# Windowed attention and feed-forward: half of the score matmuls move behind the output projection, and the transposes of the attention output behind the first half

## The chip, the cores and the metric

The kernel runs on the 8 cores of one Trainium2 chip. Each core takes 2 of the 16 sequences, 8192 tokens, and the cores exchange nothing. The metric is the device time of the slowest core in microseconds.

## The reference

Each token attends to its own window of 128 tokens and to the one before, with 16 heads of 64; then comes a layer norm, a feed-forward with a rank-32 correction, and a second layer norm.

```python
q = x @ Wq + bq;  k = x @ Wk + bk;  v = x @ Wv + bv        # x: 16 x 4096 x 1024, f32
dots = einsum('bwie,bwje->bwij', bq, bk) * d ** (-0.5)     # bk: window w-1 and w, 256 keys
dots = where(causal_mask | pad_mask, mask_value, dots)
out = einsum('bwij,bwje->bwie', softmax(dots), bv)
x = layernorm(x + out @ Wo + bo)
x = layernorm(x + (x @ W.T + b) + (x @ V_r) @ C.T)
```

## The kernel before

A core works through 64 windows of 128 tokens (`NW`), in an order that the program writes out by hand: the loop `for gi in range(NW + 2)` of L615 emits the instructions of each engine, and each engine runs its own queue in that order. One step of the loop holds the attention of window gi, the output projection and first layer norm of window gi - 1, and the feed-forward and second layer norm of window gi - 2. Four windows make a group: in its first step (`wt_ == 0`) the projections Q, K and V of all four are computed (L648, L671), in its second (`wt_ == 1`) the next group's x is loaded, cast on POOL (L598) and transposed by DMA (L605). A sequence has 32 windows; the first one of a sequence (`first`) has no window before it, so its scores are half as many.

The stages of a step on TensorE, in order: `post_A1(gi - 1)` transposes the attention output `ao` into bank u1 (L377), which VectorE copies to `aofm` (L383); `post_X(gi - 2)` transposes `x2b` into bank u0 (L408), copied to `x2fm` (L414); the projections, if any; the scores (L712) for 8 values of g, two heads each, into the four banks `ps[g % 4]`, each followed by an exponential on ScalarE (L733; L727 in a first window) that writes `ep`; `post_XR(gi - 2)` (L426) computes the 32 correction rows into bank `ps[0]`, so it waits for the last exponential that reads that bank; `post_A2(gi - 1)` (L394), the output projection, 16 matmuls of 512 columns into p0 and p1; the row sums of the exponentials (L769), which wait until VectorE has multiplied all of `ep` by the causal mask in one instruction (L750), and this waits for all eight exponentials; `post_CORR(gi - 2)` (L475), which starts the accumulation of the feed-forward in p0 and p1 once `post_B1` on VectorE (L454) has read A2's result there; the attention matmuls (L813) into u0 and u1; `post_C1(gi - 2)` (L488), 16 matmuls of 512 columns.

VectorE has between these: the copies, the mask, the reciprocal of the sums (L777), the additions of `post_B1` (L454), the small operations of the layer norm (`_ln`, L537 to L566), the division by the sums that writes `ao` (L829), and the additions of `post_C2` (L514). ScalarE has the eight exponentials, then the layer norm of gi - 1 (L544, L559, L563, L572, L581), then that of gi - 2 (with L581 writing `outb`). All that a step issues on ScalarE stands behind the last layer norm of the step before. POOL adds the biases (`pre_B` L441, `pre_C2` L499) and stores the output (L526).

`Res` keeps for each buffer who wrote and who read it last, and turns this into semaphore waits at the place where an instruction is emitted. So a wait follows from the order in which the program is written: whoever writes bank s0 after XR waits for XR's reader.

Of the kernel before, what the change touches and what calls it, by code (L numbers as in the profile page):

```python
# [10 lines left out]
AF = mybir.ActivationFunctionType  # L11
# [10 lines left out]
W = 128  # L22
# [4 lines left out]
PHASE = int(os.environ.get("ATH_PHASE", "9"))  # L27
SUB = int(os.environ.get("ATH_SUB", "9"))
# [75 lines left out]
def build_program(n_windows=64):  # L104
    assert n_windows % STW == 0
    NW = n_windows
# [20 lines left out]
    kb = KB()  # L127
# [28 lines left out]
    qfm = S("qfm", [128, NCH, STW * W], BF16)  # L156
    kfm = S("kfm", [128, NCH, STW * W], BF16)
    kprev = S("kprev", [128, NCH, W], BF16)
    v_sb = S("v_sb", [128, STW, D], BF16)
    vprev = S("vprev", [128, D], BF16)  # L160
    ep = S("ep", [128, 8, 512], BF16)
# [16 lines left out]
    ps = [P(f"ps{i}", [128, 512], F32) for i in range(4)]  # L178
# [15 lines left out]
    R = {name: Res() for name in  # L194
         ["xb0", "xb1", "xb2", "xb3", "xfm", "qfm", "kfm", "kprev", "v",
          "vprev", "ao", "aofm", "r16", "y1", "y2",
          "x2_0", "x2_1", "x2b_0", "x2b_1", "x2fm_0", "x2fm_1", "xr",
          "u0", "u1", "p0", "p1", "stgA", "stgB", "stgC",
          "cols1", "cols2", "ident", "m01", "ones"]}
# [8 lines left out]
    with ctx:  # L208
# [4 lines left out]
            waits=[t], inc="gp")  # L213
# [5 lines left out]
            waits=[t], inc="gp")  # L219
# [36 lines left out]
        for oc in range(NCH):  # L256
            buf, res = stg[i % 2]
            tok = kb.emit("sy", lambda e, s=wf_h[oc * 128:(oc + 1) * 128, :], b=buf:
                          e.dma_start(out=b[:], in_=s), waits=res.wr(),
                          inc=f"di{i % 2}", n=16)  # L260
            res.did_wr(tok)
            tok = kb.emit("ve", lambda e, b=buf: e.tensor_copy(out=xb[:, 0, :], in_=b[:]),
                          waits=res.rd() + R["xb0"].wr(), inc="ve")
# [3 lines left out]
            fns = [  # L267
                (lambda e, ci=ci, pb=p0bf: e.transpose(
                    pb[0:128, ci * 128:(ci + 1) * 128],
                    xb[:, 0, ci * 128:(ci + 1) * 128], ident[:]))  # L270
                for ci in range(NCH)]
            tok = kb.group("pe", fns,
                           waits=R["xb0"].rd() + R["ident"].rd() + R["p0"].wr(),
                           inc="pe")
            R["xb0"].did_rd(tok)
            R["p0"].did_wr(tok)
            tok = kb.emit("ac", lambda e, oc=oc, pb=p0bf: e.activation(
                wt[:, :, oc * 128:(oc + 1) * 128],
                pb[0:128, 0:1024].rearrange("p (c f) -> p c f", c=NCH), AF.Copy),
                waits=R["p0"].rd(), inc="ac")  # L280
# [3 lines left out]
        for oc in range(NCH):  # L284
            buf, res = stg[i % 2]
            tok = kb.emit("sy", lambda e, s=cm_h[oc * 128:(oc + 1) * 128, :], b=buf:
                          e.dma_start(out=b[:, 0:32], in_=s), waits=res.wr(),
                          inc=f"di{i % 2}", n=16)
            res.did_wr(tok)
            tok = kb.emit("ve", lambda e, b=buf: e.tensor_copy(  # L290
                out=xb[:, 0, 0:32], in_=b[:, 0:32]),
                waits=res.rd() + R["xb0"].wr(), inc="ve")
# [3 lines left out]
            tok = kb.emit("pe", lambda e, pb=p1bf: e.transpose(  # L296
                pb[0:32, 0:128], xb[:, 0, 0:32], ident[:]),
                waits=R["xb0"].rd() + R["ident"].rd() + R["p1"].wr(), inc="pe")
            R["xb0"].did_rd(tok)
            R["p1"].did_wr(tok)  # L300
            tok = kb.emit("ac", lambda e, oc=oc, pb=p1bf: e.activation(
                ct[:, oc * 128:(oc + 1) * 128], pb[0:32, 0:128], AF.Copy),
                waits=R["p1"].rd(), inc="ac")
# [3 lines left out]
        for src_h, dst in [(bq_h, bqc), (bk_h, bkc), (bv_h, bvc)]:  # L307
            for c in range(NCH):
                tok = kb.emit("sy", lambda e, s=src_h[c * 128:(c + 1) * 128], d=dst, c_=c:
                              e.dma_start(out=d[:, c_:c_ + 1],  # L310
                                          in_=s.rearrange("(p o) -> p o", o=1)),
                              inc="dc", n=16)
                w_toks.append(tok)
        tok = kb.emit("sy", lambda e: e.dma_start(out=bo_row, in_=bo_h.rearrange("(o f) -> o f", o=1)), inc="dc", n=16)
# [57 lines left out]
        def head_slice(buf, h, fr):  # L372
            return buf[64 * (h % 2):64 * (h % 2) + 64, h // 2, fr]

        def post_A1(gi):
            u1bf = u1[:].bitcast(BF16)
            fns = [(lambda e, c=c: e.transpose(  # L377
                u1bf[0:128, c * 128:(c + 1) * 128],
                ao[:, c * 128:(c + 1) * 128], ident[:])) for c in range(NCH)]
            tok = kb.group("pe", fns, waits=R["ao"].rd() + R["u1"].wr(), inc="pe")  # L380
            R["ao"].did_rd(tok)
            R["u1"].did_wr(tok)
            tok = kb.emit("ve", lambda e: e.tensor_copy(  # L383
                out=aofm[:], in_=u1bf[0:128, 0:1024].rearrange(
                    "p (c f) -> p c f", c=NCH)),
                waits=R["u1"].rd() + R["aofm"].wr(), inc="ve")
            R["u1"].did_rd(tok)
            R["aofm"].did_wr(tok)

        def post_A2(gi):  # L390
            for half in range(2):
                bank = p0 if half == 0 else p1
                bres = R["p0"] if half == 0 else R["p1"]
                fns = [(lambda e, ci=ci, b=bank, h=half: e.matmul(  # L394
                    b[:], aofm[:, ci, :], wo[:, ci, h * 512:(h + 1) * 512],
                    start=(ci == 0), stop=(ci == NCH - 1))) for ci in range(NCH)]
                tok = kb.group("pe", fns,
                               waits=R["aofm"].rd() + bres.wr(),
                               inc="pe")
                R["aofm"].did_rd(tok)  # L400
                bres.did_wr(tok)
# [213 lines left out]
        for gi in (range(NW + 2) if PHASE >= 1 else []):  # L615
# [3 lines left out]
            first = (gi % WPS == 0)  # L619

            if gi - 1 >= 0 and gi - 1 < NW and PHASE >= 4:
                post_A1(gi - 1)
                pre_B(gi - 1)
            if gi - 2 >= 0 and PHASE >= 4:
                post_X(gi - 2)
# [65 lines left out]
                load_x(st + 1)  # L691
                cast_xb(st + 1)

            for g in (range(8) if att and PHASE >= 2 else []):
                bank, bres = ps[g % 4], R[f"s{g % 4}"]
                fns = []
                for hh in range(2):
                    h = g + 8 * hh
                    q_sl = head_slice(qfm, h, slice(wt_ * W, (wt_ + 1) * W))
                    jts = [] if first else [0]  # L700
                    jts.append(1)
                    for jt in jts:
                        if jt == 0:
                            if wt_ == 0:
                                k_sl = head_slice(kprev, h, slice(0, W))
                            else:
                                k_sl = head_slice(kfm, h, slice((wt_ - 1) * W, wt_ * W))
                        else:
                            k_sl = head_slice(kfm, h, slice(wt_ * W, (wt_ + 1) * W))
                        reg = (2 * hh + jt) * 128  # L710
                        fns.append(lambda e, b=bank, r=reg, ks=k_sl, qs=q_sl:
                                   e.matmul(b[:, r:r + 128], ks, qs,  # L712
                                            start=True, stop=True))
                w_ = (bres.wr() + R["qfm"].rd()
                      + (R["kprev"].rd() if (wt_ == 0 and not first) else [])
                      + R["kfm"].rd())
                tok = kb.group("pe", fns, waits=w_, inc="pe")
                bres.did_wr(tok)
                R["qfm"].did_rd(tok)
                R["kfm"].did_rd(tok)  # L720
                if wt_ == 0 and not first:
                    R["kprev"].did_rd(tok)
                eres = R[f"ep{g}"]
                if SUB < 1:
                    continue
                if first:
                    tok = kb.emit("ac", lambda e, b=bank, g=g: e.activation(  # L727
                        ep[:, g, :].rearrange("p (hh x) -> p hh x", hh=2)[:, :, 128:256],
                        b[:].rearrange("p (hh x) -> p hh x", hh=2)[:, :, 128:256],
                        AF.Exp, scale=0.125),  # L730
                        waits=bres.rd() + eres.wr(), inc="ac")
                else:
                    tok = kb.emit("ac", lambda e, b=bank, g=g: e.activation(  # L733
                        ep[:, g, :], b[:], AF.Exp, scale=0.125),
                        waits=bres.rd() + eres.wr(), inc="ac")
                bres.did_rd(tok)
                eres.did_wr(tok)

            if gi - 2 >= 0 and PHASE >= 4:
                post_XR(gi - 2)  # L740
            if gi - 1 >= 0 and gi - 1 < NW and PHASE >= 4:
                post_A2(gi - 1)

            if att and PHASE >= 3 and SUB >= 2:
                ep_cur = ep[:].rearrange("p g (hhjt x) -> p (g hhjt) x",
# [169 lines left out]
```

How the kernel before makes its waits and increments, by code:

```python
        def run(engine_obj, eng_name):  # L849
            for fn, ws, inc_sem, inc_n in kb.ops[eng_name]:
                for sname, val in ws:
                    engine_obj.wait_ge(sems[sname], val)
                inst = fn(engine_obj)
                if inc_sem:
                    inst.then_inc(sems[inc_sem], inc_n)
```

## Time and profile before

| | us |
|---|---|
| two runs of the kernel | 2406.72 and 2600.86 |
| their median | 2503.79 |
| the profiled execution | 2405.85 |
| its span on the slowest core (core 6) | 2404.3 |
| spans of the 8 cores | 2395.8 to 2404.3 |
| mean granted TensorE clock of the 8 cores | 0.848 to 0.850 of full speed |

The profile is one execution on the slowest core. "Start" counts from the start of its span. Of a merged row the busy time runs from the first start to the last end; ends of matmuls are modelled, so two stages that follow without a gap overlap a little in the rows. The span exceeds no core's by more than 0.4%, so one core can be read for all.

### The profile page before, as it was taken

The numbers are of one execution on the slowest core, as the hardware profiler recorded it, in microseconds if no ns is written. First come the engines' busy times: TensorE is split into PE (matmuls) and PEld (weight loads), VectorE is DVE, ScalarE is ACT, GpSimd is POOL, SyncE is SP. The second block draws the span as 40 slices with busy tenths as digits, with TensorE's granted clock in tenths as the row PEclk, the third lists the DMA queues.
The fourth block names the chain that finished last, engine by engine and source line by source line (L and its number), as shares of the span: only waits on it lengthen the run. The fifth ranks groups of instructions, "written<-read, shape, count | busy, mean of one in ns | idle before, by whom it ended". The sixth has DMA issues, their size and how long they took to land.

```text
span 2404.3 us, 37359 instructions; the slowest of 8 cores (2395.8 to 2404.3 us)
## 1 busy us (share of the span) xinstructions
PE 1791.1 (74%) x12924; PEld 904.9 (38%) x12924; DVE 804.2 (33%) x1902; ACT 855.4 (36%) x1381; POOL 420.0 (17%) x297
## 2 busy tenths in 40 slices
PE   0117697887879797887879787887969788787975
PEld 0003343443434343443444343444434344343432
DVE  1112333423233433423333333423333342423332
ACT  2200424344342524334242424334252424434253
POOL 0010112112021212112031211211131211202112
PEclk9978697888979797888979798887979788897977
DMA  6521111101011111101111110101111110101000
GB/s 192 159 49 42 27 45 31 58 16 55 29 36 44 36 54 30 60 14 41 36 45 44 34 55 24 66 12 35 44 45 44 32 58 16 58 25 36 9 19 35
DMA packets 111294, 107.60 MB, mean 45 GB/s; under 512 B 89602, under 2 KB 89602, under 8 KB 111108
## 3 DMA queue, kind: packets, MB, share of 16 engines
q1 hardware_dynamic: 101892, 71.66, 10.6%
q0 software_dynamic: 9216, 33.56, 3.5%
q8 instruction: 105, 1.72, 0.3%
q14 instruction: 81, 0.66, 0.1%
HBM read 54.81 MB, written 33.55 MB: 37 GB/s over the span
## 4 chain that ended last, share of the span: by engine, by line
PE 60%; ACT 16%; DVE 11%; issue 5%; DMA 5%; SPq 2%; ACTq 1%; DVEq 1%; POOL 0%; POOLq 0%
PE p L648 18%; PE p L394 14%; PE p L488 10%; PE p L671 9%; ACT ep L733 8%; DVE y L454 4%; ACT aofm L544 3%; PE u L813 2%; PE ps L426 2%; ACT outb L581 2%; PE u L769 2%; DVE y L514 2%; SPq L605 2%; DVE ao L829 1%; PE p L475 1%
## 5 line engine op out<-in xcount | busy, mean ns | idle before, releaser
L544 ACT ACTIVATE aofm<-y 128x1024 bf16<-128x1024 f32 x128 | 135.3, 1057 | 590.4 <-DVE y L454 438.2
L712 PE MATMUL ps<-qfm,kfm 64*128 64x128 bf16 x1792 | 172.1, 253 | 224.2 <-ACT ep L733 220.3
L394 PE MATMUL p<-wo,aofm 128*128 128x512 bf16 x1024 | 335.5, 501 | 0.0
L526 POOL DMA_DIRECT2D out<-outb x64 | 36.7, 573 | 1691.1 <-DVE x2fm L414 1634.2
L733 ACT ACTIVATE ep<-ps 128x512 bf16<-128x512 f32 x496 | 296.2, 597 | 83.6 <-PE ps L712 8.4
L488 PE MATMUL p<-wt,x2fm 128*128 128x512 bf16 x1024 | 310.5, 471 | 0.0
L681 ACT CAST v_sb<-p 128x512 bf16<-128x512 f32 x128 | 75.0, 586 | 637.2 <-PE p L671 635.7
L648 PE MATMUL p<-xfm,wq 128*128 128x512 bf16 x1024 | 228.8, 382 | 63.7 <-DMA xfm<-xb 36.7
L671 PE MATMUL p<-wv,xfm 128*128 128x512 bf16 x1024 | 223.6, 379 | 0.0
L648 PE MATMUL p<-xfm,wk 128*128 128x512 bf16 x1024 | 223.6, 379 | 0.0
L712 PEld LDWEIGHTS ps<-qfm,kfm 64*128 64x128 bf16 x1792 | 106.8, 107 | 272.8 <-issue 268.0
L394 PEld LDWEIGHTS p<-wo,aofm 128*128 128x128 bf16 x1024 | 120.3, 123 | 195.2 <-issue 147.2
L432 DVE CAST xr<-ps 32x128 bf16<-32x128 f32 x64 | 17.8, 279 | 494.6 <-PE ps L426 494.6
L488 PEld LDWEIGHTS p<-wt,x2fm 128*128 128x128 bf16 x1024 | 115.7, 117 | 166.4 <-issue 105.4
L648 PEld LDWEIGHTS p<-xfm,wq 128*128 128x128 bf16 x1024 | 99.1, 98 | 186.8 <-issue 74.9
L441 POOL TENSOR_TENSOR y<-x_sb,bcomb_bc 128x1024 f32<-128x1024 f32 x64 | 136.5, 2132 | 63.6 <-ACT x L581 59.0
L671 PEld LDWEIGHTS p<-wv,xfm 128*128 128x128 bf16 x1024 | 100.3, 98 | 120.7
L648 PEld LDWEIGHTS p<-xfm,wk 128*128 128x128 bf16 x1024 | 100.2, 98 | 120.8
L658 DVE TENSOR_SCALAR qfm<-p,bqc 128x512 bf16<-128x512 f32 x128 | 96.1, 751 | 144.2 <-PE p L648 138.6
L499 POOL TENSOR_TENSOR y<-x,bffn_bc 128x1024 f32<-128x1024 f32 x64 | 135.8, 2122 | 12.9 <-POOL y L441 12.9
L658 DVE TENSOR_SCALAR kfm<-p,bkc 128x512 bf16<-128x512 f32 x128 | 96.2, 751 | 124.9 <-PE p L648 124.9
L475 PE MATMUL p<-ct,xr 32*128 32x512 bf16 x128 | 54.6, 428 | 110.5 <-DVE y L454 110.0
(81 smaller groups left out, 1722.5 us busy)
## 6 DMA issues: line engine op xcount, KB each, us to landing
x_sb<-x SPq DMA_DIRECT2D x16, 2048.0 KB, 8.8
out<-outb POOLq DMA_DIRECT2D x64, 512.0 KB, 3.0
xfm<-xb SPq DMA_TRANSPOSE x512, 2.3
y<-Wq SPq DMA_DIRECT2D x8, 512.0 KB, 4.0
y<-Wk SPq DMA_DIRECT2D x8, 512.0 KB, 4.2
y<-Wv SPq DMA_DIRECT2D x8, 512.0 KB, 4.2
y<-Wo SPq DMA_DIRECT2D x8, 512.0 KB, 4.2
y<-Wf SPq DMA_DIRECT2D x8, 512.0 KB, 4.5
```

The lines of the kernel that those rows point to most:

```text
L394: fns = [(lambda e, ci=ci, b=bank, h=half: e.matmul(b[:], aofm[:, ci, :], wo[:, ci, h * 512:(h + 1) * 512], start=(ci == 0), stop=(ci == N ...
L441: tok = kb.emit("gp", lambda e, w_=wt_, p_=par: e.tensor_tensor(out=y1[:], in0=x_sb[:, p_, w_, :], in1=bcomb_bc[:], op=ALU.add), waits=R[" ...
L454: e.scalar_tensor_tensor(out=y1[:, h * 512:(h + 1) * 512], in0=b[:], scalar=1.0, in1=y1[:, h * 512:(h + 1) * 512], op0=ALU.mult, op1=ALU.a ...
L475: tok = kb.emit("pe", lambda e, b=bank, h=half: e.matmul(b[:], xr[:], ct[:, h * 512:(h + 1) * 512], start=True, stop=False), waits=R["xr"] ...
L488: fns = [(lambda e, ci=ci, b=bank, h=half, pw=pw: e.matmul(b[:], x2fm[:, pw, ci, :], wt[:, ci, h * 512:(h + 1) * 512], start=False, stop=( ...
L499: tok = kb.emit("gp", lambda e, pw=pw: e.tensor_tensor(out=y2[:], in0=x2[:, pw, :], in1=bffn_bc[:], op=ALU.add), waits=R["y2"].wr() + R[f" ...
L544: tok = kb.emit("ac", lambda e: e.activation(aofm[:].rearrange("p c f -> p (c f)"), ybuf[:], AF.Square, accum_out=cols[:, C_VAR:C_VAR + 1] ...
L648: fns = [(lambda e, ci=ci, b=bank, co=co, wm=wmat: e.matmul(b[:], wm[:, ci, co * 128:(co + 1) * 128], xfm[:, ci, :], start=(ci == 0), stop ...
L658: e.tensor_scalar(out=d[:, co, :], in0=b[:], scalar1=bi[:, co:co + 1], scalar2=None, op0=ALU.add),
L671: fns = [(lambda e, ci=ci, b=bank, tc=tc, h=half: e.matmul(b[:], xfm[:, ci, tc * W:(tc + 1) * W], wv[:, ci, h * 512:(h + 1) * 512], start= ...
L712: e.matmul(b[:, r:r + 128], ks, qs, start=True, stop=True))
L733: tok = kb.emit("ac", lambda e, b=bank, g=g: e.activation(ep[:, g, :], b[:], AF.Exp, scale=0.125), waits=bres.rd() + eres.wr(), inc="ac")
```

## The change

The instructions stay the same. On TensorE `post_A1(gi - 1)` moves from the head of the step to behind the scores of g = 0 to 3; `post_XR(gi - 2)` and `post_A2(gi - 1)` then follow, and the scores of g = 4 to 7 come behind them. The scores' loop becomes a function that is called twice. With `post_A1` its VectorE copy moves behind that of `post_X`. The step then reads X, projections, scores 0 to 3, A1, XR, A2, scores 4 to 7, sums, CORR, attention, C1.

```diff
             if gi - 1 >= 0 and gi - 1 < NW and PHASE >= 4:
-                post_A1(gi - 1)
                 pre_B(gi - 1)
             if gi - 2 >= 0 and PHASE >= 4:
                 post_X(gi - 2)
@@
-            for g in (range(8) if att and PHASE >= 2 else []):
-                bank, bres = ps[g % 4], R[f"s{g % 4}"]
...
+            def scores_half(lo, hi):
+              for g in range(lo, hi):
+                  bank, bres = ps[g % 4], R[f"s{g % 4}"]
...
+            if att and PHASE >= 2:
+                scores_half(0, 4)
+            if gi - 1 >= 0 and gi - 1 < NW and PHASE >= 4:
+                post_A1(gi - 1)
             if gi - 2 >= 0 and PHASE >= 4:
                 post_XR(gi - 2)
             if gi - 1 >= 0 and gi - 1 < NW and PHASE >= 4:
                 post_A2(gi - 1)
+            if att and PHASE >= 2:
+                scores_half(4, 8)
```

## Rows read from the trace of the kernel before

**Rows 1.** The page: busy time of TensorE, share of the span, instructions.

```profile
PE 1791.1 (74%) x12924; PEld 904.9 (38%) x12924; DVE 804.2 (33%) x1902; ACT 855.4 (36%) x1381; POOL 420.0 (17%) x297
```

**Rows 2.** Waits, whole span: who waited for whom, total us, times, longest.

```profile
PE ps L712 <- ACT ep L733: 249.8, 248, 5.0
...
PE p L475 <- DVE y L454: 110.0, 125, 1.7
...
DVE ep L750 <- ACT ep L733: 60.6, 62, 6.1
...
DVE aofm L383 <- DVE cols L566: 11.1, 62, 0.5
```

**Rows 3.** Time line of window gi = 38: start, us, engine, line, operation.

```profile
1495.36 0.61 PE L377 MATMUL u<-ident,ao 128*128 128x128 bf16 x8
...
1495.81 0.61 PE L408 MATMUL u<-ident,x2b 128*128 128x128 bf16 x8
...
1498.99 1.24 ACT L581 ACTIVATE outb<-y,cols 128x1024 f32<-128x1024 f32 x1 [0.47 <-DVE cols L566]
...
1500.37 5.81 ACT L733 ACTIVATE ep<-ps 128x512 bf16<-128x512 f32 x8
...
1501.12 0.58 PE L712 MATMUL ps<-qfm,kfm 64*128 64x128 bf16 x4 [4.13 <-ACT ep L733]
...
1504.09 1.01 PE L426 MATMUL ps<-x2fm,vr 128*32 128x128 bf16 x8 [0.16 <-ACT ep L733]
...
1505.04 4.83 PE L394 MATMUL p<-wo,aofm 128*128 128x512 bf16 x16
...
1506.28 1.23 DVE L750 TENSOR_TENSOR ep<-ep,m 128x2048 bf16<-128x2048 bf16 x1 [0.80 <-ACT ep L733]
...
1509.71 0.94 PE L769 MATMUL u<-ones_c,ep 128*128 128x1 bf16 x32
...
1512.03 0.37 PE L475 MATMUL p<-ct,xr 32*128 32x512 bf16 x1 [1.38 <-DVE y L454]
...
1513.14 1.11 PE L813 MATMUL u<-v_sb,ep 128*128 128x64 bf16 x32
...
1514.08 5.30 PE L488 MATMUL p<-wt,x2fm 128*128 128x512 bf16 x16
```

**Rows 4.** Stretches of gi = 38: busy us by engine; PEclk is TensorE's clock.

```profile
1496.50:1500.30 3.80, 0.49 (x16) 0.31 (x12) 1.55 (x7) 2.81 (x5) 0.00 (x0) 1.00 0.13 26
...
1505.40:1507.40 2.00, 2.00 (x6) 0.76 (x5) 1.21 (x2) 0.63 (x2) 0.43 (x1) 0.50 0.09 17
```

**Rows 5.** Time line of an opening window, gi = 4, TensorE.

```profile
360.31 0.21 PE L712 MATMUL ps<-qfm,kprev 64*128 64x128 bf16 x1 [1.00 <-ACT ep L733]
...
363.29 0.61 PE L426 MATMUL ps<-x2fm,vr 128*32 128x128 bf16 x8 [0.36 <-ACT ep L733]
...
363.82 5.31 PE L394 MATMUL p<-wo,aofm 128*128 128x512 bf16 x16
...
373.28 3.62 PE L488 MATMUL p<-wt,x2fm 128*128 128x512 bf16 x16
```

**Rows 6.** Time line of a second window, gi = 29, TensorE.

```profile
1205.83 5.94 PE L394 MATMUL p<-wo,aofm 128*128 128x512 bf16 x16
...
1213.94 0.58 PE L475 MATMUL p<-ct,xr 32*128 32x512 bf16 x1 [1.39 <-DVE y L454]
...
1215.25 1.89 PE L813 MATMUL u<-v_sb,ep 128*128 128x64 bf16 x32
1216.95 5.51 PE L488 MATMUL p<-wt,x2fm 128*128 128x512 bf16 x16
```

**Rows 7.** Time line of gi = 64, the step without scores, TensorE.

```profile
2367.65 1.01 PE L426 MATMUL ps<-x2fm,vr 128*32 128x128 bf16 x8 [4.29 <-DVE x2fm L414]
2368.59 4.84 PE L394 MATMUL p<-wo,aofm 128*128 128x512 bf16 x16
```

**Rows 8.** The line of the mask: times, ns min/median/max.

```profile
L750 DVE TENSOR_TENSOR ep<-ep,m x64: 1224/1226/1920, 244.0 to 2349.3; 128x2048 bf16<-128x2048 bf16 x64
```

More of the change, by code:

```diff
@@ L692, in build_program @@
                 cast_xb(st + 1)
-            for g in (range(8) if att and PHASE >= 2 else []):
-                bank, bres = ps[g % 4], R[f"s{g % 4}"]
[L696 to L737, printed above, removed]
@@ new lines, in scores_half @@
+            def scores_half(lo, hi):
+              for g in range(lo, hi):
+                  bank, bres = ps[g % 4], R[f"s{g % 4}"]
+                  fns = []
+                  for hh in range(2):
+                      h = g + 8 * hh
+                      q_sl = head_slice(qfm, h, slice(wt_ * W, (wt_ + 1) * W))
+                      jts = [] if first else [0]
+                      jts.append(1)
+                      for jt in jts:
+                          if jt == 0:
+                              if wt_ == 0:
+                                  k_sl = head_slice(kprev, h, slice(0, W))
+                              else:
+                                  k_sl = head_slice(kfm, h, slice((wt_ - 1) * W, wt_ * W))
+                          else:
+                              k_sl = head_slice(kfm, h, slice(wt_ * W, (wt_ + 1) * W))
+                          reg = (2 * hh + jt) * 128
+                          fns.append(lambda e, b=bank, r=reg, ks=k_sl, qs=q_sl:
+                                     e.matmul(b[:, r:r + 128], ks, qs,
+                                              start=True, stop=True))
+                  w_ = (bres.wr() + R["qfm"].rd()
+                        + (R["kprev"].rd() if (wt_ == 0 and not first) else [])
+                        + R["kfm"].rd())
+                  tok = kb.group("pe", fns, waits=w_, inc="pe")
+                  bres.did_wr(tok)
+                  R["qfm"].did_rd(tok)
+                  R["kfm"].did_rd(tok)
+                  if wt_ == 0 and not first:
+                      R["kprev"].did_rd(tok)
+                  eres = R[f"ep{g}"]
+                  if SUB < 1:
+                      continue
+                  if first:
+                      tok = kb.emit("ac", lambda e, b=bank, g=g: e.activation(
+                          ep[:, g, :].rearrange("p (hh x) -> p hh x", hh=2)[:, :, 128:256],
+                          b[:].rearrange("p (hh x) -> p hh x", hh=2)[:, :, 128:256],
+                          AF.Exp, scale=0.125),
+                          waits=bres.rd() + eres.wr(), inc="ac")
+                  else:
+                      tok = kb.emit("ac", lambda e, b=bank, g=g: e.activation(
+                          ep[:, g, :], b[:], AF.Exp, scale=0.125),
+                          waits=bres.rd() + eres.wr(), inc="ac")
+                  bres.did_rd(tok)
+                  eres.did_wr(tok)
```

## The prediction

> **What bounds the kernel now.** I read the page first: TensorE is busy for 74% of the span [rows 1], more than twice as long as any other engine. So it leads, but it is not full, and the question is what it waits for. The table of waits answers: the largest wait in the steady part is that of the score matmuls of L712 for the exponentials of L733, 249.8 us in 248 waits, then 110.0 us in which the correction matmuls of L475 wait for VectorE [rows 2]. The change touches the first.
>
> Next I read the time line of one ordinary window, gi = 38 [rows 3]. TensorE does eight transposes of `ao` (A1) at 1495.36, eight of `x2b` (X), the first 16 score matmuls, and then nothing for 4.13 us. The four score banks are full, and ScalarE can't empty them yet: its queue still holds the second layer norm of an older window, whose last piece writes `outb` (L581) at 1498.99. The first exponential starts at 1500.37; I call this moment E. The eight follow at a pace of 0.745 us (5.81 us in all) and each frees one bank: scores 4 to 7 start at E + 0.75 and then 0.745 us apart, the rank-32 matmuls (XR, L426) at 1504.09 = E + 3.72, the output projection (A2, L394) at 1505.04 and the row sums (L769) at 1509.71. The last exponentials and the mask (L750, from 1506.28 for 1.23 us) lie beneath A2: when A2 is done, the sums start at once. That cover is what the reader is to see. After the sums come the reciprocal, two additions that empty p0 and p1, the two CORR matmuls (first at 1512.03), the attention matmuls (L813, 1513.14) and the feed-forward (C1, L488, 1514.08).
>
> A view by stretches gives TensorE's clock [rows 4]: 1.00 (2.4 GHz) into the idle stretch, 0.50 (1.2 GHz) after it, well into A2. The 16 matmuls of C1 take 3.62 us where the clock is up, in an opening window [rows 5], and 5.30 in gi = 38. A whole stage at the lower level would be 16 x 512 columns at 1.2 GHz, 6.83 us and 0.2 for the last one's end.
>
> Four windows make a group. An opening window (gi a multiple of 4) has the projections of all four ahead of its scores [rows 5]; 15 of them have a predecessor. The second window of a group meets a lower clock in attention [rows 6] (15 with all stages). The third and fourth are like gi = 38 (32 in all).
>
> **The change, part by part.** No instruction is added or removed. A1, XR, A2 and scores 4 to 7 change places on TensorE, and on VectorE the copy to `x2fm` now stands ahead of that to `aofm`. ScalarE's, POOL's and SP's queues keep their order, and so do their DMAs.
>
> (a) *A1 behind the first scores.* Its 0.45 us (1495.36 to X, at 1495.81) are the same either way. In an ordinary window they stay inside the idle stretch. In an opening window they leave the stretch ahead of the projections and fall where TensorE sits idle for 1.00 us before 360.31 [rows 5]: -0.45 us. The copies to `aofm` and `x2fm` wait for VectorE's layer norm as now (L383 for L566 in 62 of 64 [rows 2]), and the later of them, 0.69 us each, is done by about E + 0.5, before A2 wants it.
>
> (b) *XR needs one exponential, not five.* It may start when bank s0 is read, where score group 4 starts now: E + 0.75 for E + 3.72, a gain of 2.97 us. In an opening window 360.31 for 363.29, 2.98 us.
>
> (c) *A2.* The same 16 matmuls, but at which clock? The nearest row is the window gi = 64, which has no scores: 4.29 us idle, XR, and A2 right behind it in 4.84 us [rows 7]. The worst of now are the second windows with 5.94 [rows 6]. I take 5.36, between the two: +0.53 over the 4.83 of third and fourth windows, -0.58 in second ones. In an opening window dense work runs right up to A2; there I take 3.62 for 5.31: -1.69.
>
> (d) *Scores 4 to 7 behind A2.* This is the bill. Exponentials 4 to 7, the mask and the sums follow one upon the other, with the rest of the window behind the sums. From A2's end: four score matmuls 0.50 (0.58 at the lower clock [rows 3], less at the upper, and a hand-over of 0.1); four exponentials 3 x 0.745 + 0.60 = 2.83; 0.13 to the mask; mask 1.23; 0.11 to the sums. Together 4.80 us where there was none; the cover of before, A2, now lies ahead of them. In second windows POOL's casts run beside the mask, which then takes up to 1.92 [rows 8]; I add half of the difference, 0.3. VectorE's L454 stands behind the mask in its queue, so CORR, attention and C1 are late by the same.
> The Trainium skill (TensorE: Matmul & The Clock Gate, on what overlaps in packed matmuls) says that matmuls start and end strictly in program order, only weight loads being pulled ahead. By that rule the 4.80 us can't be filled by work behind the sums, and the loss stands as in my sum. The trace agrees: every stage of gi = 38 starts in the order of the code.
>
> (e) *The clock behind the new gap.* It holds about 4.2 us without a matmul, then the sums and the 1.38 us before CORR. The clock fell after the 4.13 us stretch of gi = 38, so I expect the lower level from CORR on in all 62 windows, as second windows have it now: CORR's start to attention 1.31 (for 1.11), attention to C1 1.70 (for 0.94), C1 5.51 (for 5.30, in opening windows for 3.62) [rows 3, 5, 6].
> The Trainium skill (TensorE: Matmul & The Clock Gate, Part 1) says that the lower clock is the default and that only activity lifts it. That rule speaks against this change, which puts one more rest into each window; by it (e) is a loss, as taken.
>
> Sum for a third or fourth window: -2.97 + 0.53 + 4.80 + 0.20 + 0.76 + 0.21 = +3.53. For a second: -2.97 - 0.58 + 5.10 = +1.55. For an opening one: -0.45 - 2.98 - 1.69 + 4.80 + 0.20 + 0.76 + 1.89 = +2.53. Total 32 x 3.53 + 15 x 1.55 + 15 x 2.53 = 113 + 23 + 38 = 174 us. The first window has only scores to reorder, the last two have none: nothing. Against the profiled execution, 2405.85 us, that makes 2580 us. The two runs shown are 2406.72 and 2600.86 with a median of 2503.79; the traced execution is like the first of them, and my number is on that scale.
>
> **Rivals.** *The gap is paid but doesn't lower the clock* for CORR, attention and C1. Then 62 x (0.20 + 0.76) and C1 at 3.62 for 5.51, 62 x 1.89, fall away: 177 us, so 2403 us, no change. For it: the sums run in the midst of the rest. Against: a rest of the same length ahead of E lowers the clock now. *The denser burst keeps the clock up through both rests*, A2 included: then A2 is 3.62 for 5.36 in the 47 later windows too, 82 us less: 2321 us, faster by 3.5%. It decides where both rests leave the clock at 1.00; rows 4 and 7 speak against it. *Both bursts fall badly against the clock*: A2 and C1 at the lower level to the end, 7.0 each: 47 x 1.64 + 62 x 1.49 = 169 us more, 2749 us. For it: A2 of second windows comes near (5.94). Against: no row shows a whole stage so.
>
> **How the numbers follow.** Forecast 0.82, first rival 0.07, second 0.02, third (the half of the way, beyond 2670) 0.09. Range: low end with A2 at 4.66 (0.7 less in the 47, a little under gi = 64's: -33) and C1 at 4.56, halfway to 3.62 (62 x 0.95: -59): 2488. High end with A2 and C1 at 6.26, just over halfway to 7.0: 47 x 0.90 + 62 x 0.75 = 89, 2669. Some 2%, or 50 us, is what a measurement of this kernel can tell from no change. Slower by more (beyond 2454): 0.90; within 2%: 0.07; faster: 0.03.
>
> **What would show it.** XR should start at E + 0.75; the wait of L712 for L733 should shrink to next to nothing but for rests that now end in XR; a gap of some 4 us should stand before L769, ended by the mask; the mask's wait for L733, 60.6 us now [rows 2], should grow by about 62 x 2.8 = 174; L813 should start 1.7 us before C1. I am wrong if the sums start closer than 4 us to A2's end, if L813 stays at 0.94, or if C1 drops toward 3.62.

## The result

The changed kernel takes 2566.31 us at the median of 11 runs, against 2580 forecast. Its ratio to the kernel before is 1.062, with a 95% interval of 1.057 to 1.066: slower by 6%. Both medians of the two kernels contain some disturbed executions; the ratio is of undisturbed ones, and the profiled executions, 2563.85 and 2405.85 us, are such.

The page of the changed kernel, TensorE's and the other engines' busy time:

```profile
span 2562.2 us, 37216 instructions; the slowest of 8 cores (2549.9 to 2562.2 us)
...
PE 1737.9 (68%) x12733; PEld 888.3 (35%) x12924; DVE 795.3 (31%) x1902; ACT 855.1 (33%) x1381; POOL 408.6 (16%) x297
```

Against [rows 1] no engine works more: the 158 us by which the span grew are idle time. (The page counts 191 matmul records fewer, while the 12924 weight loads are complete. The missing ones are single first matmuls, mostly of A2 and C1, so a row of 15 stands below where 16 ran; I then take the start from the weight load, PEld.)

The waits of the changed kernel, whole span:

```profile
DVE ep L756 <- ACT ep L733: 516.7, 62, 9.2
...
PE u L775 <- DVE ep L756: 264.6, 64, 4.4
...
PE ps L426 <- ACT ep L733: 191.7, 60, 4.4
...
PE p L475 <- DVE y L454: 100.3, 125, 1.7
```

The largest wait of [rows 2], 249.8 us of the scores for the exponentials, is gone. In its place stand two: XR (L426) for the first exponential, 191.7 us, which is the idle stretch ahead of E under a new name, and the sums (now L775) for the mask (now L756), 264.6 us in 64 waits, 4.1 us each. The second has no counterpart in the kernel before but for 3 us in one window.

The same window gi = 38 as in [rows 3], time line of the changed kernel:

```profile
1585.67 0.61 PE L408 MATMUL u<-ident,x2b 128*128 128x128 bf16 x8
...
1590.68 2.83 ACT L733 ACTIVATE ep<-ps 128x512 bf16<-128x512 f32 x4
...
1591.43 1.01 PE L426 MATMUL ps<-x2fm,vr 128*32 128x128 bf16 x8 [4.03 <-ACT ep L733]
...
1592.37 0.13 PEld L394 LDWEIGHTS p<-wo,aofm 128*128 128x128 bf16 x2 [0.20 <-issue]
...
1598.29 0.64 PE L712 MATMUL ps<-qfm,kfm 64*128 64x128 bf16 x16
1598.78 2.83 ACT L733 ACTIVATE ep<-ps 128x512 bf16<-128x512 f32 x4 [5.27 <-PE ps L712]
1601.71 1.23 DVE L756 TENSOR_TENSOR ep<-ep,m 128x2048 bf16<-128x2048 bf16 x1 [8.89 <-ACT ep L733]
...
1603.08 0.94 PE L775 MATMUL u<-ones_c,ep 128*128 128x1 bf16 x32 [4.16 <-DVE ep L756]
...
1605.41 0.58 PE L475 MATMUL p<-ct,xr 32*128 32x512 bf16 x1 [1.39 <-DVE y L454]
...
1606.72 1.89 PE L819 MATMUL u<-v_sb,ep 128*128 128x64 bf16 x32
...
1608.37 0.19 PEld L488 LDWEIGHTS p<-wt,x2fm 128*128 128x128 bf16 x2
...
1613.06 0.61 PE L408 MATMUL u<-ident,x2b 128*128 128x128 bf16 x8
```

E is 1590.68. ScalarE's eight exponentials have become four and four with 5.27 us between them, which is A2; the second four, the mask and the sums then follow with nothing on TensorE beside them. From the start of scores 4 to 7 to the sums it is 4.79 us.

The clock of that window, in stretches (busy us by engine, then PEclk, DMA share, GB/s):

```profile
1592.40:1597.00 4.60, 4.27 (x11) 1.61 (x12) 0.28 (x1) 0.97 (x2) 3.54 (x2) 0.50 0.41 127
1598.90:1603.00 4.10, 0.03 (x2) 0.00 (x0) 1.23 (x1) 2.27 (x4) 0.00 (x0) 1.00 0.15 32
1605.40:1608.40 3.00, 2.77 (x34) 1.86 (x35) 1.34 (x7) 1.65 (x4) 0.00 (x0) 0.50 0.14 29
```

The new gap is entered at 1.00 and left at 0.50: CORR and the attention run at the lower level.

### The profile page after: what moved, and what is told of

It reads as the page before. It is cut to its first block, busy times and chain, and to the rows that moved or that the text cites. A ratio compares the mean times of both kernels' runs of the same rounds, so it can differ in the third digit from the quotient of the medians.

```text
span 2562.2 us, 37216 instructions; the slowest of 8 cores (2549.9 to 2562.2 us)
## 1 busy us (share of the span) xinstructions
PE 1737.9 (68%) x12733; PEld 888.3 (35%) x12924; DVE 795.3 (31%) x1902; ACT 855.1 (33%) x1381; POOL 408.6 (16%) x297
## 4 chain that ended last, share of the span: by engine, by line
PE 60%; ACT 15%; DVE 12%; issue 6%; DMA 4%; SPq 2%; ACTq 1%; DVEq 0%; POOL 0%; POOLq 0%
PE p L647 15%; PE p L394 13%; PE p L488 11%; PE p L670 9%; ACT ep L733 7%; PE u L819 4%; DVE y L454 4%; DVE ep L756 3%; ACT aofm L544 3%; PE u L775 2%; ACT outb L581 2%; PE ps L426 2%; DVE y L514 2%; SPq L605 1%; PE p L475 1%
## 5 line engine op out<-in xcount | busy, mean ns | idle before, releaser
L394 PE MATMUL p<-wo,aofm 128*128 128x512 bf16 x960 | 324.9, 510 | 17.9 <-issue 15.3
L488 PE MATMUL p<-wt,x2fm 128*128 128x512 bf16 x961 | 286.9, 463 | 13.8 <-issue 13.7
L756 DVE TENSOR_TENSOR ep<-ep,m 128x2048 bf16<-128x2048 bf16 x64 | 78.4, 1225 | 540.3 <-ACT ep L733 516.7
L775 PE MATMUL u<-ones_c,ep 128*128 128x1 bf16 x2016 | 60.1, 164 | 264.6 <-DVE ep L756 264.6
L426 PE MATMUL ps<-x2fm,vr 128*32 128x128 bf16 x512 | 58.3, 284 | 199.8 <-ACT ep L733 191.7
L775 PEld LDWEIGHTS u<-ones_c,ep 128*128 128x128 bf16 x2016 | 56.4, 98 | 273.9 <-issue 273.9
L475 PE MATMUL p<-ct,xr 32*128 32x512 bf16 x128 | 73.7, 577 | 100.8 <-DVE y L454 100.3
```

The costliest lines, as they stand in the source:

```text
L394: fns = [(lambda e, ci=ci, b=bank, h=half: e.matmul(b[:], aofm[:, ci, :], wo[:, ci, h * 512:(h + 1) * 512], start=(ci == 0), stop=(ci == N ...
L426: fns = [(lambda e, ci=ci, pw=pw, bi=bi: e.matmul(ps[bi][0:32, 128:256], vr[:, ci, :], x2fm[:, pw, ci, :], start=(ci == 0), stop=(ci == NC ...
L488: fns = [(lambda e, ci=ci, b=bank, h=half, pw=pw: e.matmul(b[:], x2fm[:, pw, ci, :], wt[:, ci, h * 512:(h + 1) * 512], start=False, stop=( ...
L756: tok = kb.emit("ve", lambda e, epc=ep_cur: e.tensor_tensor(out=epc, in0=epc, in1=m01[:].unsqueeze(1).broadcast_to([128, 16, 128]), op=ALU ...
L775: e.matmul(u0[:, h:h + 1], ep[:, g, r:r + 128], ones_c[:], start=st, stop=sp))
```

## The experiments

The theory: what costs is the chain from the last four exponentials to the sums, since the order leaves no matmul beside it, and the lower clock behind the gap; what is won is the start of XR and A2. The rivals: the move of A1 or of XR itself costs; the clock alone costs; VectorE is the bound. The edits are shown as the order of the calls, shortened. Times are set against the kernel before on the same chip, 2403.6 to 2408.3 us at the median.

**One part at a time.** Only A1 moved (`a1_moved`):

```diff
 scores_half(0, 4)
 post_A1(gi - 1)
-post_XR(gi - 2)
-post_A2(gi - 1)
 scores_half(4, 8)
+post_XR(gi - 2)
+post_A2(gi - 1)
```

> Of the change only the move of A1: scores 0 to 3, A1, scores 4 to 7, XR, A2. My theory (the loss is the uncovered chain exponentials 4 to 7, mask, sums, with the clock behind it): this step costs nothing and wins 0.45 us in each of 15 opening windows, 2395 to 2405 us, no change that can be measured. Rival (the swapped copies on VectorE or the later A1 hold up A2): a good part of the +160 us shows here, above 2440.

Measured: 2358.84 us, ratio 0.979 (0.977 to 0.981). The rival is refuted, but so is the size of mine: 48 us are won where I expected 7. The next run asks why. It differs in that opening windows keep A1 at the head of the step (`a1_ordinary_only`):

```diff
+if wt_ == 0: post_A1(gi - 1)   # head of the step
 post_X(gi - 2)
 ...
 scores_half(0, 4)
-post_A1(gi - 1)
+if wt_ != 0: post_A1(gi - 1)
 scores_half(4, 8)
```

> As a1_moved, but in opening windows A1 stays at the head of the step; only in the others it is behind scores 0 to 3. Theory C (a1_moved won 48 us although only 0.45 us moved in 15 windows, because the shorter opening window makes the clock rise at a better place in the three that follow): without the 0.45 us the gain is gone, 2395 to 2406 us. Rival D (A1's new place, or the swapped copies, helps in the ordinary windows themselves): 2355 us, as a1_moved.

Measured: 2404.98 us, ratio 0.999 (0.998 to 1.000). All 48 us hang on A1's place in 15 opening windows. The work is the same in both, so I read a second window, gi = 29, of `a1_moved`, TensorE's time line:

```profile
1183.36 4.38 PE L394 MATMUL p<-wo,aofm 128*128 128x512 bf16 x15 [0.33 <-issue]
...
1191.01 1.11 PE L819 MATMUL u<-v_sb,ep 128*128 128x64 bf16 x32
1192.17 5.09 PE L488 MATMUL p<-wt,x2fm 128*128 128x512 bf16 x15
```

and the same window of `a1_ordinary_only`:

```profile
1212.12 1.89 PE L821 MATMUL u<-v_sb,ep 128*128 128x64 bf16 x32
1214.23 5.10 PE L488 MATMUL p<-wt,x2fm 128*128 128x512 bf16 x15 [0.22 <-issue]
```

The attention stands at 1.89 us as in [rows 6] where A1 is at the head, and at 1.11 where it is not. Over the whole trace, the second windows average 24.02 us in `a1_moved` and 25.78 in the other (from one window's transposes of `x2b` to the next's), and the mean granted clock is 0.867 against 0.850. That is 26 of the 46 us between the two runs; some 13 are A1's own (below), and the rest lies in third windows (24.04 for 24.40) and in gi = 32 (58.52 for 61.56). In the other opening windows levels only change places: from A2 to the sums it is 3.38 us on average for 4.91, and from C1 to the next window 4.83 for 3.27. So with a shift of less than 1 us in the opening window most of the following windows run at another level. That the clock is how it comes about rests on these rows; what decides the moment of its rise was not varied by itself.

A smaller part I had overlooked is in the opening windows themselves. The changed order also takes the copy to `aofm` (0.69 us) out of VectorE's queue ahead of the first bias addition of Q, which the third group of projection matmuls waits for. The kernel before, gi = 40:

```profile
1548.62 0.75 DVE L658 TENSOR_SCALAR qfm<-p,bqc 128x512 bf16<-128x512 f32 x1 [0.17 <-DVE x2fm L414]
...
1549.51 2.75 PE L648 MATMUL p<-xfm,wq 128*128 128x512 bf16 x12 [1.77 <-DVE qfm L658]
```

and the changed kernel, gi = 36:

```profile
1498.14 0.75 DVE L657 TENSOR_SCALAR qfm<-p,bqc 128x512 bf16<-128x512 f32 x1 [0.18 <-DVE x2fm L414]
...
1499.04 3.18 PE L647 MATMUL p<-xfm,wq 128*128 128x512 bf16 x13 [1.35 <-DVE qfm L657]
```

TensorE's wait is 1.35 for 1.77 us: A1's move wins 0.45 + 0.42 = 0.87 us in an opening window, not 0.45.

The other part alone, the changed kernel with A1 back at the head of each step (`after_a1_head`):

```diff
+post_A1(gi - 1)                # head of the step
 post_X(gi - 2)
 ...
 scores_half(0, 4)
-post_A1(gi - 1)
 post_XR(gi - 2)
 post_A2(gi - 1)
 scores_half(4, 8)
```

> The changed kernel with A1 back at the head of the step: XR and A2 ahead of scores 4 to 7 is all that is changed. Arrangement alone: 0.45 us more in each of 15 opening windows than the changed kernel, 2573 us. If the clock answers here too as it did in a1_moved (48 us for 0.45 us moved): 2573 to 2620 us. If A1's new place is itself a part of the loss: below 2560 us.

Measured: 2562.93 us, ratio 1.065 (1.063 to 1.067), against 2566.31 of the changed kernel, measured at another time. The whole loss is that of XR and A2 ahead of scores 4 to 7. The run meets none of my three cases (2573, up to 2620, below 2560): A1's 0.87 us in 15 windows don't show on top of it. Its mean clock is 0.838 where the changed kernel has 0.829, which may be what offsets them; no run shows it.

**XR ahead of scores 4 to 7, A2 behind them** (`xr_early`, and `xr_only` with A1 at the head):

```diff
 scores_half(0, 4)
 post_A1(gi - 1)
 post_XR(gi - 2)
-post_A2(gi - 1)
 scores_half(4, 8)
+post_A2(gi - 1)
```

> A1 and XR behind scores 0 to 3, but scores 4 to 7 again ahead of A2. My theory: XR starts at E + 0.75, bank s0 is free again when its copy has been read (about E + 2.2), scores 4 to 7 are done by about E + 4.2, in time for exponentials that would come at E + 2.98 and later; the mask is not late and A2 starts at E + 4.3 to 4.7 as before: 2380 to 2420 us. Rival (XR ahead of scores 4 is what costs, through bank s0): above 2460.

> As xr_early, but A1 stays at the head of the step as in the kernel before. If the two gains add (48 us of a1_moved within the 138 us of xr_early): 2315 us. If XR's place ahead of scores 4 to 7 brings it all (A2 starts 0.8 us sooner and at a better moment of the clock): 2270 to 2285 us. If neither works without the other: 2380 or more.

Measured: 2267.64 us, ratio 0.942 (0.940 to 0.944), and 2302.83 us, ratio 0.957 (0.956 to 0.959). The rival, that XR's place costs, is refuted: it is a large gain. The changed kernel and `xr_early` differ in one exchange, A2 with scores 4 to 7, and stand 299 us apart. For the first I had expected 2380 us at the least, 110 too much; of the second's cases none fits well, it lies between the sum of the two gains and XR's alone. Window gi = 42 of `xr_early`, TensorE:

```profile
1547.61 1.01 PE L426 MATMUL ps<-x2fm,vr 128*32 128x128 bf16 x8 [4.33 <-ACT ep L733]
1549.15 1.27 PE L712 MATMUL ps<-qfm,kfm 64*128 64x128 bf16 x16 [0.53 <-DVE xr L432]
1550.35 4.74 PE L394 MATMUL p<-wo,aofm 128*128 128x512 bf16 x16
1554.93 0.94 PE L775 MATMUL u<-ones_c,ep 128*128 128x1 bf16 x32
```

While XR and its copy run, ScalarE frees the other banks, so scores 4 to 7 come in one run of 1.27 us instead of four at ScalarE's pace. A2 starts at 1550.35, 2.74 us after XR, where it stood 3.92 us after XR's possible start (E + 4.67 less E + 0.75) in [rows 3]; and the mask is still covered, since the sums follow A2 at once. From E to A2 it is 1.2 us less in an ordinary window and 1.0 in an opening one, some 70 us in all, and A1's move adds 13. The remaining 55 or so of the 138 I put down to the clock, 0.882 in the mean against 0.848; no run takes that part by itself.

**The mask taken away**, in the changed kernel and in the one before:

```diff
-if att and PHASE >= 3 and SUB >= 2:
+if att and PHASE >= 3 and SUB >= 99:
     ...  # ep = ep * m01
```

> The changed kernel without the causal mask (the multiplication on VectorE and with it the masking are left out). My theory: the mask stands uncovered in each window, so the sums come 1.23 + 0.13 us sooner, 62 x 1.36 = 84 us less: about 2480 us, 2460 to 2500. Rival (the loss is the clock's alone, the chain is covered elsewhere): 2550 or more.

> The kernel before without the causal mask. My theory: the mask lies beneath A2 there, so this is worth nothing: 2395 to 2406 us. Rival (VectorE's work sets the time in either kernel): 2320 or so, as much as in the changed one.

Measured: 2459.1 us, ratio 1.021 (1.018 to 1.023), and 2401.53 us, ratio 0.998 (0.997 to 0.999). Without the mask the changed kernel loses 107 us, the kernel before 6. So the instruction stands in the open in the one and lies beneath A2 in the other, and VectorE's load is not the bound. From scores 4 to the sums it is 3.46 us on average in ordinary windows for 4.79, that is 1.33 less, where 1.36 was expected; 62 times that is 82 us. The other 25, which put the run just below the range expected, come with a higher clock (0.842 for 0.829); that they come from it is not shown apart. Time line of one such window, TensorE, changed kernel without the mask:

```profile
1675.86 0.64 PE L712 MATMUL ps<-qfm,kfm 64*128 64x128 bf16 x16
1679.32 0.95 PE L775 MATMUL u<-ones_c,ep 128*128 128x1 bf16 x32 [2.82 <-ACT ep L733]
```

**Half of A2 ahead of scores 4 to 7** (`a2_split`):

```diff
-post_A2(gi - 1)
+post_A2(gi - 1, (0,))
 scores_half(4, 8)
+post_A2(gi - 1, (1,))
```

> The changed kernel with A2 cut in two: its first 8 matmuls ahead of scores 4 to 7, its last 8 behind them, beneath the exponentials. My theory (what counts is when exponential 4 can start): it starts about 3.4 us earlier than in the changed kernel, the sums stand at about E + 9.9 for E + 9.3 in the kernel before and E + 11.9 in the changed one; in opening windows they come 1.6 us earlier than before: 2400 us, 2340 to 2450. Rival (each matmul of A2 moved ahead costs its share, cover or not): half of the loss, 2486 us.

Measured: 2414.05 us, ratio 1.004 (1.003 to 1.006), near the 2400 I expected. The rival's number, 2486, is off, but its idea isn't refuted, since both numbers count from the kernel before, where XR starts late. The run to set beside this one is `xr_early`, which differs from it in the place of these 8 matmuls alone: with 0, 8 and 16 matmuls of A2 ahead of scores 4 to 7 the time is 2267.64, 2414.05 and 2566.31 us. The first half costs 146 us and the second 152; the kernel before is matched because XR's early start pays for the first.

The traces show how. In ordinary windows the mask is done 0.79 us ahead of the sums on average in `xr_early` (2.17 in the kernel before), but 0.12 in `a2_split` and in the changed kernel: with half of A2 moved the cover is already too short, and the sums wait for the mask. The attention, in `xr_early` mostly at the upper level (0.95 us to C1), is at the lower in every ordinary window of `a2_split` (1.65). The time line of gi = 37, where the wait for the mask is 2.22 us for 4.16:

```profile
1478.30 3.59 PE L394 MATMUL p<-wo,aofm 128*128 128x512 bf16 x8
1481.83 1.04 PE L712 MATMUL ps<-qfm,kfm 64*128 64x128 bf16 x16
1482.81 1.91 PE L394 MATMUL p<-wo,aofm 128*128 128x512 bf16 x8
1486.93 0.94 PE L777 MATMUL u<-ones_c,ep 128*128 128x1 bf16 x32 [2.22 <-DVE ep L758]
```

**The clock, by added work.** Sixteen matmuls of no use, in the new gap (`after_fill`, into bank u1) and in the stretch ahead of E of the kernel before (`before_fill`, into bank p0):

```diff
 scores_half(4, 8)              # after_fill; before_fill: behind scores_half(0, 4)
+if att and 2 <= gi:
+    for c in range(16):
+        matmul(u1, wq[:, c % NCH, 0:128], wo[:, c % NCH, 0:512])
```

> The changed kernel with 16 matmuls of 512 columns on constant weights, written to bank u1 and thrown away, in the 4.2 us between scores 4 to 7 and the sums (from step 2 on). My theory (the clock falls because of this gap, and the lower clock costs 0.20 + 0.76 us ahead of C1 and about 1.2 us in C1): the added work fits into the gap at the upper clock (3.5 us), and 62 x 2.1 = 130 us go: 2436 us, 2400 to 2480. Rival (the clock behind the gap is set by something else, or the gap costs only its own length): 2550 or more, since work was only added.

> The kernel before with 16 such matmuls, written to bank p0, in the idle stretch ahead of E, between scores 3 and 4. My theory (that stretch is what lowers the clock for XR and A2): XR takes 0.54 for 0.94 us and A2 3.45 for 4.67 (5.78 in second windows): 32 x 1.6 + 15 x 2.7 = 92 us less, 2315 us, 2270 to 2360. Rival (the clock is not worth that): 2390 to 2420.

Measured: 2506.11 us, ratio 1.042 (1.040 to 1.044), and 2365.42 us, ratio 0.984 (0.982 to 0.986). Both kernels became faster by having more to do, so the clock's part is real. Both gains are less than half of what I expected: 60 us for 130, and 38 for 92. In `before_fill` the clock is kept through the idle stretch and lost afterwards, gi = 31 (added work; scores 4 to 7; A2):

```profile
1232.20:1235.80 3.60, 3.60 (x18) 1.45 (x16) 1.90 (x5) 2.54 (x6) 0.00 (x0) 1.00 0.13 27
1236.40:1239.20 2.80, 1.50 (x16) 0.89 (x16) 0.00 (x0) 2.36 (x4) 2.57 (x3) 1.00 0.47 187
1240.40:1242.40 2.00, 2.00 (x5) 0.64 (x6) 1.13 (x2) 0.90 (x2) 0.70 (x1) 0.50 0.00 0
```

Scores 4 to 7 at ScalarE's pace leave TensorE busy for 1.50 of 2.80 us, and behind them the clock is at 0.50, with no idle stretch of 4 us in between. XR is at the lower level like this in 27 of the 30 third and fourth windows from gi = 6 on. So the clock fell behind a thin stretch too, and my theory, which held the gap alone responsible, was too narrow. In `after_fill` CORR and the attention are at the lower level in part of the windows all the same (CORR's start to the attention averages 1.21 us in third and fourth windows, between the 1.11 and 1.31 of the two levels).

**Work that is of use in the gap.** In `c1_in_gap` the feed-forward goes where the exponentials and the mask run, and A2 ahead of them:

```diff
 scores_half(0, 4)
-post_A1(gi - 1)                # back at the head of the step
-post_XR(gi - 2)
 post_A2(gi - 1)
+post_XR(gi - 2)
+post_B1(gi - 1)
 scores_half(4, 8)
+post_CORR(gi - 2)
+post_C1(gi - 2)
 # mask
+post_B2(gi - 1)
 # sums, reciprocal
-post_B1(gi - 1); post_B2(gi - 1); post_CORR(gi - 2)
 # attention
-post_C1(gi - 2)
+# additions of post_C2(gi - 2), ahead of the division that writes ao
```

> A new order that fills the gap instead: scores 0 to 3, A2, XR, the additions that read A2, scores 4 to 7, CORR, C1, then the sums and the attention; the layer norm of gi - 1 is emitted ahead of the sums, the additions of gi - 2 ahead of the division by the sums. My theory (the chain from the last exponential to the sums costs only what no matmul covers): C1's 3.5 to 5.3 us lie beneath exponentials and mask, A2 lies in the rest ahead of E, the clock stays up for longer: 5 us or more off each ordinary window, 2050 us, 1950 to 2200. Rival (ScalarE's and VectorE's chains bound the window already): 2280 or more.

Measured: 2184.7 us, ratio 0.907 (0.904 to 0.911). Better than either kernel and within the range, but 135 us above the 2050 I had put first: A2 at the lower clock and XR's copy held up exponential 4 by 2.08 to 3.86 us on ScalarE in the two windows I read. `c1_gap2` takes this away:

```diff
 scores_half(0, 4)
-post_A2(gi - 1)
-post_XR(gi - 2)
-post_B1(gi - 1)
+post_A2(gi - 1, (0,))
 scores_half(4, 8)
+post_XR(gi - 2)                # writes u0[0:32, 128:256], not ps[0]
+post_A2(gi - 1, (1,))
+post_B1(gi - 1)
```

> As c1_in_gap, but scores 4 to 7 come behind the first half of A2, XR writes its 32 rows into bank u0, so that no score bank waits for it, and the second half of A2 follows. Theory (in c1_in_gap ScalarE stands idle for 2.1 to 3.9 us ahead of exponential 4, and this delays mask and sums): the idle time goes to below 0.5 us, 1 to 2 us off each ordinary window, 2184 - 47 x 1.5 = about 2110 us, 2070 to 2150. Rival (the chain of layer norms on ScalarE and VectorE is what bounds the window there): 2165 or more.

Measured: 2130.38 us, ratio 0.886 (0.884 to 0.887). Time line of a second window, gi = 45, ScalarE, VectorE and TensorE:

```profile
1558.12 2.83 ACT L733 ACTIVATE ep<-ps 128x512 bf16<-128x512 f32 x4
...
1560.68 0.79 PE L712 MATMUL ps<-qfm,kfm 64*128 64x128 bf16 x16
1561.17 2.83 ACT L733 ACTIVATE ep<-ps 128x512 bf16<-128x512 f32 x4 [0.23 <-PE ps L712]
...
1564.83 1.22 DVE L761 TENSOR_TENSOR ep<-ep,m 128x2048 bf16<-128x2048 bf16 x1 [0.17 <-DVE y L453]
...
1565.11 3.63 PE L487 MATMUL p<-wt,x2fm 128*128 128x512 bf16 x16
1568.57 0.94 PE L783 MATMUL u<-ones_c,ep 128*128 128x1 bf16 x32
```

ScalarE waits 0.23 us between the exponentials. C1 covers the mask, runs at the upper level (3.63 us, as in [rows 5]), and the sums follow it at once. The cover that the changed kernel lost is back, with other work in its place.

## Why the prediction was right, and where it was not

For gi = 38 the period is 1613.06 less 1585.67, 27.39 us, against 23.86 before: +3.53, which is the sum I wrote. Term by term:

| term, third or fourth window | forecast | measured in gi = 38 |
|---|---|---|
| (b) XR starts sooner | -2.97 | -2.97 (E + 0.75) |
| (c) A2 | +0.53 | +1.25 (5.92 for 4.67, start to start) |
| (d) uncovered chain | +4.80 | +4.79 |
| (e) CORR to attention | +0.20 | +0.20 |
| (e) attention | +0.76 | +0.75 |
| (e) C1 | +0.21 | -0.49 (4.65 for 5.14) |

(a) A1 costs nothing in ordinary windows: right. In opening windows it wins 0.87 us for the 0.45 forecast; the step that failed is "the copies are the same": one of them left the queue ahead of the Q additions.

(b) and (d) are right to the hundredth in such windows. They rest on ScalarE's and VectorE's work and on the order, and hardly on the clock: the chain of (d) varies by less than 0.01 us over 61 of the 62 full windows. `after_nomask` and `before_nomask` show the part of the mask by itself; `xr_early`, which exchanges A2 and scores 4 to 7 again, shows that the order is what costs.

(c) and (e) come from the clock, and there two terms are mis-sized and cancel, which is luck: that the sum meets 3.53 says less than it seems. A2 took 0.7 us more than I took, C1 0.7 us less. The nearest rows, [rows 7] for A2 and [rows 6] for C1, gave the kind of stage that would be slow but not how long the clock stays down in it. That CORR and the attention would be wholly at the lower level is right (1.31 and 1.89 us). In opening windows A2 stays up (3.56 us), as forecast, and C1 takes 5.06 us (the mean of 6.76 from the attention to the next step, less 1.70), for 5.35 forecast.

In second windows three terms are off. For gi = 29 A2 rose by 0.53 us where I had it fall by 0.58, C1 fell by 0.6 where I had no change, and the chain is 4.79 for 5.10. The 0.3 us in it, for POOL's casts beside the mask, didn't come: the mask now starts behind the casts. Before, gi = 29, then the changed kernel in the same window and over the whole span:

```profile
1206.88 5.36 POOL L598 CAST xb<-x_sb 128x1024 bf16<-128x1024 f32 x4 [0.25 <-POOL y L499]
1207.08 1.92 DVE L750 TENSOR_TENSOR ep<-ep,m 128x2048 bf16<-128x2048 bf16 x1 [0.44 <-ACT ep L733]
...
1278.61 4.55 POOL L598 CAST xb<-x_sb 128x1024 bf16<-128x1024 f32 x4 [0.25 <-POOL y L499]
1284.09 1.23 DVE L756 TENSOR_TENSOR ep<-ep,m 128x2048 bf16<-128x2048 bf16 x1 [8.71 <-ACT ep L733]
...
L756 DVE TENSOR_TENSOR ep<-ep,m x64: 1224/1225/1227, 248.7 to 2509.7; 128x2048 bf16<-128x2048 bf16 x64
```

Opening windows grew by 1.98 us (forecast 2.53), second ones by 1.28 (1.55), third and fourth by 3.49 (3.53). Each is the period of the usual window of that kind in the two traces. By the means of all windows of a kind it is 1.95, 1.84 and 3.2, since some second windows of the kernel before were faster than gi = 29 and some third ones slower than gi = 38. And gi = 32, which has half the scores and which I counted as an opening window like the others, fell by 0.8. The whole came to 158 us in the profiled executions, against 174.

Of the signs I named, all came but one: XR stands at E + 0.75, the gap ahead of the sums is 4.1 us, the attention takes 1.7 us to C1. The mask's wait for the exponentials grew to 516.7 us, by 456 and not by 174. I had counted only what was new on ScalarE; the wait is VectorE's idle time since its copy of XR's result, 8.89 us in gi = 38, and so holds A2 as well.

The first rival (the gap doesn't lower the clock) is refuted by the stretch at 0.50 behind it, the second with it. The third, A2 wholly at the lower level, was nearer for A2 than I thought: 5.92 us of 6.83. The first rule cited from the Trainium skill (TensorE: Matmul & The Clock Gate, on what overlaps in packed matmuls), matmuls in program order, agrees with this trace: in the 4.16 us before L775 no matmul from behind it ran. The second (the same page, Part 1), that activity lifts the clock, agrees in direction: the added matmuls of `before_fill` raised the mean granted clock from 0.848 to 0.908. The same run adds that a gap is not all that counts, since the clock fell there behind scores 4 to 7 without one.

## What to carry to other kernels

Before a stage is moved ahead, ask what it covers now: A2 was the cover for the exponentials and the mask, and moving it to fill one stall of 3 us opened another of 4.8. Look for the exchange that moves only what is short (XR alone ahead of the last scores won 4%, with A1's move 6%), and put the long stage that has all its inputs, here the feed-forward of an older window, beside the chain that can't be shortened (11%). Where stages run at two clock levels, a shift of under 1 us elsewhere can move the time by 2%, so a small gain or loss of a reordering is no judgement on the reordering until the granted clock of the same stages has been compared.

## What was unexpected in the hardware

Leaving A1 at the head in 15 windows or moving it, 0.87 us each and 13 us in all, changed the time by 46 us (2358.84 and 2404.98), with the mean granted clock at 0.867 and 0.850. Sixteen useless matmuls a window made a kernel faster, by 1.6% in the kernel before and by 2.3% in the changed one (2506.11 for 2566.31). Behind a stretch of scores in which TensorE was busy for 1.50 of 2.80 us the clock was at 0.50, after it had stayed at 1.00 through the dense stretch ahead. The mask on VectorE takes 1.92 us while POOL casts (L598) and 1.23 us otherwise.
